# Holding back the next expert's weight loads until the next position's columns have landed, and a coarser overflow routing

### What is the reference?

```python
xn = layernorm(x)
A = sigmoid(log_A)
B_x = xn @ B_w.T + B_b                 # 1024 x 1024
h_t = A * h_{t-1} + B_x_t              # scan over 4096 tokens
s = h @ C_w.T + C_b                    # 1024 x 1024
logits = xn @ Wr + br                  # 8 experts
w, idx = top_k(logits, 2); w = softmax(w)
y_e = (silu(xn @ W1[e]) * (xn @ W3[e])) @ W2[e]    # 1024 -> 2048 -> 1024
out = x + s * silu(sum_e c[e] * y_e)   # c: w at the two chosen experts
```

### What was edited?

Loads of the next expert now stand at steps 5 and 7 of the first position, 4 to 6 of the second and 4 to 7 of the third (table `LOADS`), and at step 4 of each position GpSimd waits until the next position's columns have landed. The four gathers are issued in steps 0 and 1 and the four scatters in steps 2 and 3, where each had a step of its own. Conditional loads run once per expert, in its second position, instead of twice. The overflow routing hands out whole pairs of 512 slots (first two positions of a triple) and single ones (the third); its arithmetic on VectorE in position 0 grows by two products and two sums per half and some ten small steps, and the index table of the weights shrinks from 24 to 8 entries a row. Nothing else differs: matmuls, buffers and the columns of each position are as before.

```diff
@@ -39,6 +39,8 @@
 RNE = 12582912.0
 NXB = 8
 PIECE = 4096
+LOADS = ({5: (0,), 7: (1,)}, {4: (2,), 5: (3,), 6: (4,)},
+         {4: (5, 6), 5: (7, 8), 6: (9, 10), 7: (11,)})
 NXR = 20
 NAZ = 8
 NY = 4
@@ -65,8 +67,7 @@
     cf = np.zeros((128, 400), np.float32)
     cf[:, 0:8] = 8 - np.arange(8)
     cf[:, 8:16] = 1.0
-    cf[:, 16:40] = np.arange(NPOS)
-    cf[:, 40:64] = np.arange(NPOS) // PPW
+    cf[:, 16:32] = np.arange(16) % E
     cf[:, 64:320] = (np.arange(256) % 32 != 0)
     cf[:, 320] = EPS
     cf[:, 321] = part
@@ -105,11 +106,11 @@
     mv = sbuf("mv", [128, NT, 2], F32)
     rstd = sbuf("rstd", [128, NT], F32)
     nmr = sbuf("nmr", [128, NT], F32)
-    sm = sbuf("sm", [128, 544], F32)
+    sm = sbuf("sm", [128, 672], F32)
     par = sbuf("par", [128, 128], F32)
     sidx = sbuf("sidx", [128, UNITS], I32)
     gidx = sbuf("gidx", [128, UNITS], I32)
-    widx = sbuf("widx", [128, 2, NPOS], U32)
+    widx = sbuf("widx", [128, 2, E], U32)
     ntab = sbuf("ntab", [128, NPOS + 1], I32)
     c12 = sbuf("c12", [128, 2, NT], F32)
 
@@ -152,22 +153,26 @@
 
     revE = con[:, 0:8]
     one8 = con[:, 8:16]
-    posi = con[:, 16:40]
-    xdef = con[:, 40:64]
+    win16 = con[:, 16:32]
     rmask = con[:, 64:320]
     epsc = con[:, 320:321]
     pidx = con[:, 321:322]
     iota4 = con[:, 324:328]
     wtab = con[:, 328:392]
     m1, m2, dd = [sm[:, i * 32:(i + 1) * 32] for i in range(3)]
-    rr, R, CB, Dv, slotf, q64, EI = [sm[:, 96 + i * 64:160 + i * 64] for i in range(7)]
+    rr, R, CB, Dv, slotf, q64, EI, CS, TH = [sm[:, 96 + i * 64:160 + i * 64] for i in range(9)]
     unitf, lanef = R, CB
-    pn, pN, pq, pcum, pbase, pt = [par[:, i * 8:(i + 1) * 8] for i in range(6)]
+    pn, pN, pq = [par[:, i * 8:(i + 1) * 8] for i in range(3)]
+    pt = par[:, 40:48]
+    pbase, ph, pg, psb, pth = [par[:, 80 + i * 8:88 + i * 8] for i in range(5)]
+    pcum2 = par[:, 24:40]
+    wcmp = sm[:, 544:672]
+    gcum, scum = par[:, 24:32], par[:, 32:40]
     fl = par[:, 48:49]
     fl1 = par[:, 49:50]
     nmax = par[:, 50:51]
     n0 = par[:, 52:53]
-    xs = par[:, 56:80]
+    xs = par[:, 56:72]
 
     wcw = ring[:, 11:13, :].rearrange("p s (k n) -> p (s k) n", n=D)
     hs_slot = [13, 14, 7, 8, 9, 10, 13, 14]
@@ -214,7 +219,7 @@
         return (NPC * e + k) % NP
 
     def n_pc(p, k):
-        return 16 * (PPW * ((NPC * (p // PPW) + k) // NP) + p % PPW + 1)
+        return 16 * (2 * ((NPC * (p // PPW) + k) // NP) + (2 if p % PPW == 2 else 1))
 
     def n_up(p, i):
         return NIT * p + i + 1
@@ -357,14 +362,14 @@
             gp.dma_start(ring[:, slot(0, k), :],
                          wall_d[k * 128:(k + 1) * 128, :]).then_inc(s_pc[slot(0, k)], 16)
 
-        def weights(p, k, which):
+        def weights(e, k, which):
             gp.indirect_dma_start(
-                out=ring[:, slot(p // PPW, k), :], out_offset=None,
+                out=ring[:, slot(e, k), :], out_offset=None,
                 in_=wall_d[:, :],
-                in_offset=bass.IndirectOffsetOnAxis(ap=widx[:, which, p:p + 1], axis=0),
+                in_offset=bass.IndirectOffsetOnAxis(ap=widx[:, which, e:e + 1], axis=0),
                 element_offset=k * 128 * PIECE,
                 bounds_check=last_weight, oob_is_err=False,
-            ).then_inc(s_pc[slot(p // PPW, k)], 16)
+            ).then_inc(s_pc[slot(e, k)], 16)
 
         def ahead(e, k):
             pe_, pk = divmod(NPC * e + k - NP, NPC)
@@ -374,7 +379,7 @@
                     gp.wait_ge(s_up, n_up(last, 2 * pk + 1))
                 else:
                     gp.wait_ge(s_y, n_y(last, 2 * (pk - 8) + 1))
-            weights(PPW * e, k, 0)
+            weights(e, k, 0)
 
         def gather(p, tiles):
             for t in tiles:
@@ -431,23 +436,21 @@
                 gp.wait_ge(s_bx, NGR * NK)
             for k in range(8):
                 gp.wait_ge(s_up, n_up(p, 2 * k + 1))
-                if 1 <= p < NPOS - 1 and k < 4:
-                    gather(p + 1, (k,))
-                if p >= 1 and k >= 4:
-                    scatter(p - 1, (k - 4,))
-                if r + 1 < PPW:
-                    weights(p + 1, k, 1)
+                if 1 <= p < NPOS - 1 and k < 2:
+                    gather(p + 1, (2 * k, 2 * k + 1))
+                if p >= 1 and k in (2, 3):
+                    scatter(p - 1, (2 * k - 4, 2 * k - 3))
+                if r == 1:
+                    weights(e, k, 1)
+                if k == 4 and p + 1 < NPOS:
+                    gp.wait_ge(s_xT[(p + 1) % 2], 64 * ((p + 1) // 2 + 1))
                 if e + 1 < E:
-                    if r == 0 and k in (1, 4, 6):
-                        ahead(e + 1, k // 3)
-                    if r == 1 and k in (2, 5):
-                        ahead(e + 1, 3 + k // 5)
-                    if r == 2 and k < 7:
-                        ahead(e + 1, 5 + k)
-            if r + 1 < PPW:
+                    for n in LOADS[r].get(k, ()):
+                        ahead(e + 1, n)
+            if r == 1:
                 for k in range(8, NPC):
                     gp.wait_ge(s_y, n_y(p, 2 * (k - 8) + 1))
-                    weights(p + 1, k, 1)
+                    weights(e, k, 1)
             if e + 1 == E and r == 0:
                 gp.dma_start(biasrow[:, :], cb_d[:, :]).then_inc(s_cw, 16)
                 gp.dma_start(wcw, cw_d[:, :].rearrange("p (k n) -> p k n", n=D)).then_inc(s_wcw, 16)
@@ -773,32 +776,56 @@
             ve.tensor_scalar(fl1, fl, -BIG, BIG, ALU.mult, ALU.add).then_inc(s_tot, 1)
             ve.wait_ge(s_tot, 10)
             ve.tensor_tensor(pn[:, 0:1], pn[:, 0:1], pt[:, 0:1], ALU.subtract).then_inc(s_tot, 1)
+            ve.wait_ge(s_tot, 11)
+            ve.tensor_scalar(pn[:, 0:1], pn[:, 0:1], float(CAP), float(2 * CAP), ALU.add, ALU.max).then_inc(s_tot, 1)
 
         def totals_b():
-            ve.wait_ge(s_tot, 11)
+            ve.wait_ge(s_tot, 12)
...
         def rank_of(i):
-            o, half, n = (O1, O2)[i], slice(32 * i, 32 * i + 32), 4 * i
+            o, half, n = (O1, O2)[i], slice(32 * i, 32 * i + 32), 8 * i
             if i == 0:
                 ve.wait_ge(s_rank, 3)
-                ve.wait_ge(s_tot, 18)
+                ve.wait_ge(s_tot, 30)
             ve.tensor_tensor(je(t0), je(o), ej(rank), ALU.mult).then_inc(s_rsum, 1)
             ve.tensor_tensor(je(t1), je(o), over_j(pbase), ALU.mult).then_inc(s_rsum, 1)
-            ve.wait_ge(s_rsum, n + 2)
+            ve.tensor_tensor(je(L), je(o), over_j(psb), ALU.mult).then_inc(s_rsum, 1)
+            ve.tensor_tensor(je(incl), je(o), over_j(pth), ALU.mult).then_inc(s_rsum, 1)
+            ve.wait_ge(s_rsum, n + 4)
             ve.reduce_sum(R[:, half], je(t0), AX.X).then_inc(s_rsum, 1)
             ve.reduce_sum(CB[:, half], je(t1), AX.X).then_inc(s_rsum, 1)
-            ve.wait_ge(s_rsum, n + 4)
+            ve.reduce_sum(CS[:, half], je(L), AX.X).then_inc(s_rsum, 1)
+            ve.reduce_sum(TH[:, half], je(incl), AX.X).then_inc(s_rsum, 1)
+            ve.wait_ge(s_rsum, n + 8)
 
         def slots_a():
             ve.tensor_scalar(EI, rr, -1.0, 8.0, ALU.mult, ALU.add).then_inc(s_slot, 1)
@@ -807,7 +834,7 @@
             ve.tensor_scalar(Dv, Dv, RNE, -RNE, ALU.add, ALU.add).then_inc(s_slot, 1)
             ve.wait_ge(s_slot, 3)
             ve.scalar_tensor_tensor(slotf, Dv, -3.0, R, ALU.mult, ALU.add).then_inc(s_slot, 1)
-            ve.tensor_scalar(q64, Dv, 1.0, float(CAP), ALU.add, ALU.min).then_inc(s_slot, 1)
+            ve.tensor_scalar(q64, Dv, 1.0 - CAP, 0.0, ALU.add, ALU.min).then_inc(s_slot, 1)
             ve.wait_ge(s_slot, 5)
             ve.scalar_tensor_tensor(slotf, slotf, float(CAP), Dv, ALU.mult, ALU.add).then_inc(s_slot, 1)
             ve.scalar_tensor_tensor(q64, EI, 0.0, q64, ALU.is_equal, ALU.mult).then_inc(s_slot, 1)
@@ -817,25 +844,39 @@
 
         def slots_b():
             ve.wait_ge(s_slot, 9)
+            ve.tensor_scalar(EI, q64, 1.0 / 512.0, 1.0 / 1024.0 - 0.5, ALU.mult, ALU.add).then_inc(s_slot, 1)
+            ve.tensor_scalar(Dv, q64, 1.0 / 1024.0, 1.0 / 2048.0 - 0.5, ALU.mult, ALU.add).then_inc(s_slot, 1)
+            ve.tensor_tensor(TH, q64, TH, ALU.is_ge).then_inc(s_slot, 1)
+            ve.wait_ge(s_slot, 12)
+            ve.tensor_scalar(EI, EI, RNE, -RNE, ALU.add, ALU.add).then_inc(s_slot, 1)
+            ve.tensor_scalar(Dv, Dv, RNE, -RNE, ALU.add, ALU.add).then_inc(s_slot, 1)
+            ve.wait_ge(s_slot, 14)
+            ve.scalar_tensor_tensor(CS, EI, float(2 * CAP), CS, ALU.mult, ALU.add).then_inc(s_slot, 1)
+            ve.scalar_tensor_tensor(CB, Dv, float(CAP), CB, ALU.mult, ALU.add).then_inc(s_slot, 1)
+            ve.wait_ge(s_slot, 16)
+            ve.tensor_tensor(CS, CS, CB, ALU.subtract).then_inc(s_slot, 1)
             ve.tensor_tensor(q64, q64, CB, ALU.add).then_inc(s_slot, 1)
-            ve.wait_ge(s_slot, 10)
+            ve.wait_ge(s_slot, 18)
+            ve.tensor_tensor(CS, CS, TH, ALU.mult).then_inc(s_slot, 1)
```

(79 more changed lines are left out.)

### What did one profiled run look like?

How to read it: one execution, slowest core, us unless ns; L and a number is a source line. 1 busy time by engine, 2 the same in 40 slices (tenths; PEclk the granted TensorE clock), 3 DMA queues, 4 the chain that set the end, 5 groups by cost and what they waited for, 6 DMA issues and landing times.

```text
span 1899.2 us, 26316 instructions; the slowest of 8 cores (1807.6 to 1899.2 us)
## 1 busy us (share of the span) xinstructions
PE 1699.0 (89%) x11010; PEld 1051.2 (55%) x11019; DVE 540.5 (28%) x838; ACT 486.9 (26%) x726; POOL 584.8 (31%) x524
## 2 busy tenths in 40 slices
PE   2767997998999899899999599979999869998897
PEld 1432634665666566566666366646677646664332
DVE  4556783221111211121111111211122201220665
ACT  4550200222222222222222122212222212221553
POOL 0001002431432333143323232423244303411786
PEclk9878998998999999999999899989999989999899
DMA  9774926898669856987899969877969994565995
GB/s 255 211 211 102 175 79 136 105 152 149 115 108 182 146 90 109 186 104 113 99 181 95 87 105 195 102 85 134 179 118 112 110 153 113 120 191 170 300 404 185
DMA packets 286006, 283.26 MB, mean 149 GB/s; under 512 B 242354, under 2 KB 242610, under 8 KB 271296
## 3 DMA queue, kind: packets, MB, share of 16 engines
q0 software_dynamic: 57360, 138.59, 42.3%
q1 hardware_dynamic: 228240, 142.85, 36.9%
q10 hardware_dynamic: 288, 0.14, 0.0%
HBM read 696.64 MB, written 58.72 MB: 398 GB/s over the span
## 4 chain that ended last, share of the span: by engine, by line
PE 51%; DMA 18%; SPq 12%; issue 10%; POOL 6%; ACT 1%; DVE 1%; POOLq 0%; DVEq 0%; ACTq 0%
PE ps L557 16%; PE ps L566 16%; PE ps L591 11%; SPq L261 11%; DMA xT<-xg 7%; PE ps L492 7%; DMA xg<-xnd,gidx 5%; POOL ring L458 5%; DMA ring<-x 3%; DMA yd<-yrow,sidx 2%; DMA yrow<-yT 2%; PE ps L494 1%; SPq L272 1%; ACT ring L969 1%; POOL ring L361 0%
## 5 line engine op out<-in xcount | busy, mean ns | idle before, releaser
L557 PE MATMUL ps<-xT,ring 128*128 128x0 bf16 x3072 | 521.4, 314 | 87.0 <-DMA xT<-xg 82.0
L919 DVE TENSOR_TENSOR hT<-sil,ps 128x512 bf16<-128x512 f32 x384 | 264.0, 688 | 1159.7 <-PE ps L566 1095.1
L566 PE MATMUL ps<-xT,ring 128*128 128x0 bf16 x3072 | 517.6, 312 | 0.0
L591 PE MATMUL ps<-hT,ring 128*128 128x0 bf16 x3072 | 454.4, 310 | 12.7 <-issue 12.2
L557 PEld LDWEIGHTS ps<-xT,ring 128*128 128x128 bf16 x3072 | 303.6, 99 | 242.3 <-DMA xT<-xg 85.9
L997 ACT ACTIVATE sil<-ps 128x512 f32<-128x512 f32 x384 | 229.1, 597 | 797.3 <-PE ps L557 736.4
L591 PEld LDWEIGHTS ps<-hT,ring 128*128 128x128 bf16 x3072 | 301.4, 98 | 161.7 <-issue 13.6
L566 PEld LDWEIGHTS ps<-xT,ring 128*128 128x128 bf16 x3072 | 304.1, 99 | 151.5
L361 POOL DMA_INDIRECT ring<-wall,widx x276 | 275.2, 997 | 285.9 <-PE ps L591 199.4
L381 POOL DMA_INDIRECT xg<-xnd,gidx x96 | 96.5, 1006 | 499.7 <-PE ps L566 444.7
L1005 ACT ACTIVATE yT<-ps 128x512 bf16<-128x512 f32 x192 | 114.4, 597 | 443.9 <-PE ps L591 406.5
(11 more groups left out here) (171 smaller groups left out, 588.3 us busy)
## 6 DMA issues: line engine op xcount, KB each, us to landing
ring<-x SPq DMA_DIRECT2D x62, 512.0 KB, 9.3
out<-ring SPq DMA_DIRECT2D x30, 512.0 KB, 8.2
ring<-wall POOLq DMA_DIRECT2D x12, 1024.0 KB
xnd<-ring SPq DMA_DIRECT2D x32, 256.0 KB, 7.7
ring<-hsd SPq DMA_DIRECT2D x8, 1024.0 KB, 12.0
xT<-yd SPq DMA_DIRECT2D x16, 512.0 KB, 9.2
xg<-yd SPq DMA_DIRECT2D x16, 512.0 KB, 9.0
ring<-wall,widx POOLq DMA_INDIRECT x276
```

The lines of the kernel that those rows point to most:

```text
L557: ins = pe.matmul(og, ring[:, k_, k * 256 + off:k * 256 + off + 128], xT[:, p % 2, k, :].shape_from_register(cols), start=(k == 0), stop=( ...
L566: ins = pe.matmul(ou, ring[:, k_, c0:c0 + 128], xT[:, p % 2, k, :].shape_from_register(cols), start=(k == 0), stop=(k == NK - 1))
L591: ins = pe.matmul(oy, ring[:, k_, i * 256 + off:i * 256 + off + 128], hT[:, i, :].shape_from_register(cols), start=(i == 0), stop=(i == NI ...
L919: ve.tensor_tensor(hT[:, i, :], sil[:, i % 2, :], bank[2 + i % 2], ALU.mult).then_inc(s_h, 1)
```

### How fast was the old version?

| | us |
|---|---|
| median of 3 runs | 1881.22 |
| lowest, highest | 1868.58, 1885.39 |
| the profiled execution, its time | 1900.98 |
| its span (core 3, the slowest) | 1899.2, granted clock 0.950 |
| span of the quickest core (core 4) | 1807.6, granted clock 0.969 |
| TensorE busy on core 3 | 1699.0 (89%) |
| share of the 16 DMA engines: software queue, hardware queue | 42.3%, 36.9% |
| eight gate matmuls at full clock | 1.30 |
| one indirect weight load on GpSimd, x276 | 0.997 each |

### What was expected?

TensorE bounds the expert positions, losing time only to late columns. Without waiting 1759 us; 10 to 25 us left on the slowest core gives 1776 to 1802, arithmetic costs 2 to 4, table returns 1: 1793 us forecast, range 1755 to 1848.

### What happened to the run time?

The edit saved 4.5% of the run time.

The changed kernel takes 1795.3 us (median of 4 runs, 1782.34 to 1805.85) against 1883.31 us (median of 4 runs, 1868.58 to 1907.52); the ratio is 0.955 with a 95% interval of 0.946 to 0.965. The profiled execution took 1793.08 us. The ratios, and the times of the experiments, leave out executions in which the cores of one die ran longer at a lower granted clock than the other's, and those over 1.5% longer than the quickest of the same kernel.

What follows compares the result with a forecast made beforehand.

Steps and rivals of the forecast that it cites:

- slow restarts: TensorE after a wait for columns: restarts at half speed, first eight matmuls taking 2.42 us against 1.30 us.
- The rate: Whole span: 91.6 us between two cores for 53.4 us more waiting, so 1 us of waiting costs 1.7 us.
- the end without any waiting: Whole kernel: with no waiting for columns it would end near 1807.6 - 49 = 1759 us.
- The rest of the waiting: Slowest core: 10 to 25 us of waiting expected to stay, giving 1776 to 1802 us.
- the 96 skipped issues: GpSimd: half of the conditional weight loads go, 96 issues of about 1 us, off the path.
- The pile-up of seven pieces: Behind step 4 of third position: pieces spill over, can hold next position's gather some 20 us; slack in about 60 us.
- The strongest way to the other side: First position of seven experts: bunched pieces delay columns or arrive late; ten us more each, at 1.7, gives about 1900 us.
- The routing arithmetic: Position 0: two products and two sums more per half, about 0.42 us each, and ten small steps; 2 to 4 us at most.
- the shorter table of indices: Table of weight indices: being shorter, it gives 1 us back.

### Why was the prediction right, and where its terms were off?

**Main cause.** The change is faster because TensorE no longer waits for columns. The columns of the next position were late because the transposes that make them were under way together with weight pieces of the next expert, and the changed order gets them landed first. The order of issues alone, with conditional loads and routing as before, took all waits for columns away on all eight cores (63.0 us per core before, 0 after), and the kernel took 1815.06 and 1828.08 us where the one before took 1861.55 to 1888.39 beside it. Routing and the single conditional load alone left 56.9 us and a time within that of before (1862.59 and 1877.94 us).

**What in the order does it.** Not the gathers' place by itself and not the later pieces by themselves. Early gathers with pieces at their old steps left 62.8 us of waits and a ratio of 1.006: they ended the waits inside an expert (0.4 us per core left), not those behind the third position, in which seven pieces go out. The seven pieces of the third position moved behind step 4, with gathers one per step, raised the waits to 91.8 us and the time to 1912 and 1921 us. The same kernel with GpSimd held at step 4 until the columns had landed had none in its one traced execution (1821.91 us). There the columns landed within 8.45 us after the first transpose was issued; without the hold 51.4 us. Early gathers with late pieces and no hold had none either (1791.08 us), since the transposes have then moved before the first piece does. So two ways lead to the one condition, no piece under way until the transposes have landed, and the changed kernel does both: its wait is an insurance that cost and brought nothing measurable here.

**Why a few pieces hold the transposes up for so long.** The four column transposes of a position are 4224 packets of 0.25 KB on the hardware queue, 1.05 MB. In the kernel with the seven pieces behind step 4 and no hold, 3173 of them had moved by 412 us, and the other 1051 took until about 454 us. In that stretch the two queues moved the same number of packets, whatever their size. Core 5 from 422 to 427 us (queue: packets, MB, share of the 16 engines):

```profile
q0 software_dynamic: 159, 0.78, 94.5%
q1 hardware_dynamic: 159, 0.04, 11.1%
```

In seven such stretches of 5 us, from 412 to 447 us, the two counts differ by 4 packets at most. The kernel before shows the same where its four column transposes took 28.21 us to get out, from 419.42 us on, and TensorE then waited until 449.69 us (core 3, 429 to 434 us):

```profile
q0 software_dynamic: 186, 1.04, 94.9%
q1 hardware_dynamic: 189, 0.05, 11.3%
```

The Trainium skill, page "DMA: Bandwidth & Descriptors", section "Queues, rings and completion order", says that each DMA engine takes turns between its queues at packet granularity. The trace agrees: packet for packet, 0.25 KB of a transpose went against 5 to 8 KB of the software queue, so the transposes got a twentieth of the bytes or less until the pieces were through.

**Where the time came from.** The prediction read 82.0 us of waiting on the slowest core, 28.6 us on the quickest, and slow restarts behind them, and it put the gain there. That held. The restart in the kernel before, core 3, in three stretches around one wait (columns: stretch, length, busy time of TensorE, weight loads, VectorE, ScalarE and GpSimd, granted clock, DMA share, GB/s):

```profile
441.00:449.00 8.00, 0.00 (x0) 0.00 (x0) 0.00 (x0) 0.15 (x1) 0.00 (x0) 0.69 1.19 191
449.00:454.00 5.00, 4.31 (x16) 2.40 (x17) 0.00 (x0) 0.60 (x1) 0.00 (x0) 0.50 1.04 197
454.00:461.00 7.00, 7.00 (x50) 4.76 (x49) 2.06 (x3) 1.79 (x3) 2.02 (x2) 0.98 0.18 44
```

After some 9 us without a matmul the granted clock was 0.50, the 1.2 GHz level, in the next 5 us, and 0.98 after. That is what the page "TensorE: Matmul & The Clock Gate" of the Trainium skill states in its Part 1, that "the default state is throttled, and activity releases the throttle". Three groups of eight matmuls took 5.66 us (449.69 to 455.35) where three warm ones take 3.4, so up to 2.3 us are lost per wait. With nine waits per core that is at most about 20 us; with the 63.0 us of waiting it makes at most 83 us, and the mean span fell by 81.7 us (1859.0 to 1777.3). That fall also holds 5.3 us of a stop in position 0 and, against it, the added arithmetic (both below).

**The rate was too high.** The prediction put the price of 1 us of waiting at 1.7 us, from the spans of two cores, and the end without any waiting at 1759 us. That is the term that failed most: over all eight cores it is 81.7 / 63.0 = 1.30, and 1.21 without the 5.3 us of the stop in position 0. Against the changed kernel without its wait (mean span 1775.4 us), the routing alone gives 1.25, the early gathers alone 1.35 and the seven later pieces 1.24. Two cores were too few to read a rate from, and they differed in more than these waits: the slower one also stood 9.6 us in position 0 (below), the quicker one did not. Another core of the same execution waited 96.1 us, more than the slowest, and took 1881.9 us. A straight line through all eight cores of the kernel before has a slope of 1.22 and ends at 1782 us without waiting, near the 1777.3 us that came. With 1.7 the end comes out too low; no core of the changed kernel came under 1766.9 us in the profiled execution.

**The rest of the waiting was too high.** The prediction left 10 to 25 us on the slowest core, and none stayed. This and the rate err in opposite directions and cancel: 1793 us was forecast, 1795.3 us measured. That the two numbers are so close is luck; that the waits were the cause is not. Part of what stands in for the waits are stops of ScalarE and VectorE without a releaser on the cores of one die: in the changed kernel the four cores with them took 1782.5 us in the mean, the four without 1772.1 us.

**The halved conditional loads were worth something.** The prediction had the 96 skipped issues that went off the path and gave them no share in the sum. With the order changed and all 192 kept the kernel took 1815.06 and 1828.08 us, with 96 it took 1795.3 us, and with none 1780.91 us. With the old order their halving brought nothing that can be told from noise (1862.59 and 1877.94 us). The first figure rests on two executions, and that kernel has the old routing too. The stops of ScalarE and VectorE go down along this row, from 79.8 to 126.4 us per core of one die over 25.5 to 78.8 us to 0 to 22.2 us; how a skipped load comes to cost this is not shown.

**The pile-up of seven pieces.** The prediction said that the seven pieces behind step 4 of the third position would spill into the next one, where there is slack. They did, off the path. What stood behind them were the transposes of rows, 20.81 us to get out (19.77 to 24.13 us at all seven experts, 5 to 6 us in other positions), and the columns' transposes followed them at 455.14 us; they were out at 461 us, 29 us before the position ended at 490. The strongest way to the other side, bunched pieces that delay columns, did not happen with the gathers early or with the hold, but a near relation of it is real: with the pieces bunched and neither of the two, the columns made in the third position itself came late and the kernel took 1912 and 1921 us; the prediction had said about 1900 for its case.

**The routing arithmetic.** Forecast at 2 to 4 us. TensorE was busy 41.40 of the 42 us from 190 to 232 before (core 3), 39.31 after (core 5), and the kernel without the wait shows 2.0 to 2.8 us of waits for VectorE there on the cores that had no stops. It is at the low end of what was said. The 1 us that the shorter table of indices was to give back does not show: GpSimd's first load that needs the table left 0.9, 1.6 and 1.3 us later than before on cores 0, 4 and 5.

**A gain that was not in the sum.** The prediction had TensorE lose time only where columns come late. It also lost some elsewhere: in position 0 it stood 13.3, 14.5, 5.1 and 9.6 us in the down projection on cores 0 to 3 of the kernel before, 5.3 us on the mean of eight cores. Waits of TensorE on core 0 before:

```profile
PE ps L591 <- ACT yT L1005: 13.3, 1, 13.3
```

ScalarE, which empties the accumulators there, stood from 310.1 to 326.2 us with no releaser in the profile; GpSimd issued 13 indirect loads, ten of them skipped, from 305.3 to 321.9 us. With the single conditional load and the old order the stop is gone, with the new order and the old conditional loads 1.7 to 7.5 us of it stay on the same cores. So each half of the change takes some of it away; why ScalarE stops is not settled.

### What carries over to other kernels?

Small-packet transfers that the next stage needs, transposes above all, should land before bulk prefetches are issued, since the queues shared the engines packet for packet here. A wait of the prefetching queue on their completion costs a few microseconds off the path (5.00 us at the place looked at). Put into the kernel whose seven pieces came late and whose gathers were not early, it ended 91.8 us of waiting per core in the execution traced. Issue order or distance alone is fragile: two half measures, each in the right direction, gave nothing and a loss; together they did without the wait. To price a stall take all cores, not the slowest and the quickest, and count the clock that is lost behind it (1.2 to 1.35 us of span for 1 us of waiting here).

### What did the runs show of the hardware?

- While both had work, the software and the hardware queue moved packets one for one, of whatever size: 159 and 159 in 5 us, 0.78 MB against 0.04 MB.
- Four transposes of 256 KB each that land within 8.45 us with no piece under way took 51.4 us with seven 1 MB loads issued from 3.7 us after the first of them on. Where pieces were under way before them their issue was held up as well: four took 44.79 us to get out, against 6 to 8 us.
- A skipped indirect load (every index out of bounds) moves nothing and is still not free. Four of them in a quiet stretch of core 3 before, 726 to 744 us, made 576 packets on the software queue and no bytes (queue: packets, MB, share of the 16 engines in the stretch):

```profile
q0 software_dynamic: 576, 0.00, 1.4%
```

  Each costs GpSimd 1 us. The page's figure for HBM reads counts 2.1 MB for each all the same ((696.64 - 495.31) / 96), so that figure is not a measure of traffic here.
- ScalarE, VectorE and GpSimd can stop together, mostly for 2 to 9 us and once for 16.6 us, with no releaser in the profile, on the cores of one die only in each profiled execution. Time of ScalarE and VectorE per core of that die: with 192 skipped loads 79.8 to 126.4 us in the new order and 10.2 to 37.3 us in the old one, with 96 of them 25.5 to 78.8 us in the changed kernel, 0 to 2.5 us in the old order and 0 to 137.1 us in that order with the seven pieces later, with none 0 to 22.2 us. So their number alone does not set it. How it comes about stays open.
